# SBUF tiles laid out in four groups instead of three in a graph layer on one core

## The diff under test

Only the order of the allocations changes; no instruction is added, removed or moved. Counted from the sizes, with addresses taken modulo 128 bytes, the tiles before stood in three groups at 0, 96 and 64 (the last holding `W2T`); now they stand in four, at 0 (`H`, `HT`), 96 (`x_hi`, `wide`, `gy`, `W1T`, now `kT_hi`/`kT_lo`), 64 (`W2T`, now `x1T_hi`/`x1T_lo`) and 32 (`MT`, `Wv`). The address of the weights less that of the moving operand, modulo 128 bytes:

| product | weights, moving | before | after |
|---|---|---|---|
| g | wide, HT | 96 | 96 |
| kT | MT, x1T | 0 | 96 |
| S (scores) | x1T, kT | 0 | 96 |
| z | gy, W1T | 0 | 0 |
| m1, m2 | H, x or gy | 32 | 32 |
| y2 | HT, wide | 32 | 32 |
| y1 | wide, W2T | 32 | 32 |
| v | x1T, Wv | 32 | 32 |

```diff
         y2, x1, result = sb("y2", [P, NB, D]), sb("x1", [P, NB, D]), sb("result", [P, NB, D])
-        x1T_hi, x1T_lo = sb("x1T_hi", [P, DB, N], F32R), sb("x1T_lo", [P, DB, N], F32R)
         kT = sb("kT", [P, DB, N])
-        kT_hi, kT_lo = sb("kT_hi", [P, DB, N], F32R), sb("kT_lo", [P, DB, N], F32R)
-        MT_hi, MT_lo = sb("MT_hi", [P, DB, D], F32R), sb("MT_lo", [P, DB, D], F32R)
         v = sb("v", [P, 2, BANK])
...
         W1T_hi, W1T_lo = sb("W1T_hi", [P, DB, HID], F32R), sb("W1T_lo", [P, DB, HID], F32R)
-        Wv_hi, Wv_lo = sb("Wv_hi", [P, DB, D], F32R), sb("Wv_lo", [P, DB, D], F32R)
+        kT_hi, kT_lo = sb("kT_hi", [P, DB, N], F32R), sb("kT_lo", [P, DB, N], F32R)
         degree, inv_count, inv_degree = sb("degree", [P, NB]), sb("inv_count", [P, NB]), sb("inv_degree", [P, NB])
         w_sum, w_masked, p_col = sb("w_sum", [P, NB]), sb("w_masked", [P, NB]), sb("p_col", [P, NB])
+        x1T_hi, x1T_lo = sb("x1T_hi", [P, DB, N], F32R), sb("x1T_lo", [P, DB, N], F32R)
         W2T_hi, W2T_lo = sb("W2T_hi", [P, HB, D], F32R), sb("W2T_lo", [P, HB, D], F32R)
+        varp = [sb(f"varp{n}", [P, 4]) for n in range(3)]
+        rstd = [sb(f"rstd{n}", [P, 4]) for n in range(3)]
+        MT_hi, MT_lo = sb("MT_hi", [P, DB, D], F32R), sb("MT_lo", [P, DB, D], F32R)
+        Wv_hi, Wv_lo = sb("Wv_hi", [P, DB, D], F32R), sb("Wv_lo", [P, DB, D], F32R)
...
-        varp = [sb(f"varp{n}", [P, 4]) for n in range(3)]
-        rstd = [sb(f"rstd{n}", [P, 4]) for n in range(3)]
```

## The program it belongs to

```python
H = (adj != 0); w = adj[0]                        # per graph: 512 x 512, and its first row
Dn = 1 / (H @ w); Be = 1 / H.sum(axis=0)
conv(x, W, b) = Dn * (H @ (Be * (H.T @ (x @ W.T)))) + b
h  = layer_norm(relu(conv(x, W1, b1)), gamma, beta)      # 256 -> 512
x1 = _layernorm(x + conv(h, W2, b2) + x)                 # 512 -> 256
q, k = split(x1 @ Wqk); v = x1 @ Wv
wt = mask * rowsum(q * (adj @ (k * mask))) / 16
out = _layernorm(x1 + softmax(wt) * v)
```

## Where the time went without the edit

| | before |
|---|---|
| median of 3 runs | 677.35 us |
| profiled execution: its own time / its span | 675.92 / 673.9 us |
| granted clock of TensorE | 0.993 |
| PE busy (matmul) | 651.1 us, 97% |
| PEld busy (weight load) | 596.3 us, 88% |
| DVE / ACT / POOL busy | 86% / 52% / 31% |
| chain that ended last: PE's share | 87% |

### One profiled run, no edit

The page is one execution under the profiler, slowest core; times in us unless marked ns, Lnnn a source line. Parts: engine busy times, 40 slices in busy tenths (PEclk is TensorE's granted clock), DMA queues, the critical chain, the costliest instruction groups (busy, mean ns, idle before and its releaser), DMA issues.

```text
span 673.9 us, 11894 instructions
## 1 busy us (share of the span) xinstructions
PE 651.1 (97%) x4382; PEld 596.3 (88%) x4382; DVE 580.9 (86%) x1561; ACT 350.1 (52%) x683; POOL 206.8 (31%) x183
## 2 busy tenths in 40 slices
PE   8979999999999999999999999999999999999992
PEld 7778999989899899989989998998989899898871
DVE  5878899898898988889898888989888998988586
ACT  5554546555554755555474555647455465645321
POOL 0244233332513324251332424133242323323201
PEclk9999999999999999999999999999999999999997
DMA  8743331332333124233322423232143323100001
GB/s 298 135 125 53 105 79 48 94 95 64 79 111 79 48 74 113 66 79 106 68 62 63 114 75 79 83 91 63 64 107 82 78 61 98 32 1 33 1 1 62
DMA packets 75770, 53.43 MB, mean 79 GB/s; under 512 B 45248, under 2 KB 62528, under 8 KB 75712
## 3 DMA queue, kind: packets, MB, share of 16 engines
q1 hardware_dynamic: 75712, 52.66, 29.4%
HBM read 36.34 MB, written 8.39 MB: 66 GB/s over the span
## 4 chain that ended last, share of the span: by engine, by line
PE 87%; DVE 3%; ACT 2%; POOL 1%; issue 0%; POOLq 0%; ACTq 0%
PE bank L319 17%; PE bank L432 12%; PE bank L443 12%; PE bank L363 11%; PE bank L347 9%; PE bank L338 8%; PE bank L414 6%; PE bank L403 6%; PE bank L382 3%; PE bank L373 2%; PE bank L386 1%; POOL gy L1263 1%; DVE stats L854 1%; ACT HT L604 0%; DVE wide L903 0%
## 5 line engine op out<-in xcount | busy, mean ns | idle before, releaser
L443 PE MATMUL bank<-W2T_hi,wide 128*128 128x256 f32 x512 | 93.7, 281 | 0.0
L627 ACT ACTIVATE r<-z 128x512 f32<-128x512 f32 x64 | 40.3, 630 | 98.8 <-DVE z L850 98.4
L1244 POOL TENSOR_TENSOR varp<-moments,eps_col 128x4 f32<-128x4 f32 x48 | 10.0, 209 | 265.8 <-DVE moments L863 265.8
L363 PE MATMUL bank<-W1T_hi,gy 128*128 128x512 f32 x256 | 81.7, 390 | 1.5 <-ACT gy L637 1.5
L443 PEld LDWEIGHTS bank<-W2T_hi,wide 128*128 128x128 f32 x512 | 79.9, 190 | 1.1 <-issue 0.4
L619 ACT ACTIVATE wide<-bank,Be 128x256 fp32r<-128x256 f32 x128 | 53.7, 471 | 42.4 <-PE bank L319 40.5
L838 DVE SCALAR_TENSOR_TENSOR wide<-bank,Be,wide 128x256 fp32r<-128x256 f32 x128 | 54.0, 473 | 24.9 <-ACT wide L619 24.9
L1263 POOL TENSOR_TENSOR gy<-y,gy 128x512 fp32r<-128x512 f32 x32 | 42.4, 1327 | 99.3 <-ACT gy L663 99.3
L443 PE MATMUL bank<-W2T_lo,wide 128*128 128x256 f32 x256 | 71.9, 281 | 0.0
L319 PE MATMUL bank<-gy,H 128*128 128x256 f32 x512 | 62.9, 281 | 3.1 <-POOL gy L1263 3.1
L319 PEld LDWEIGHTS bank<-gy,H 128*128 128x128 f32 x512 | 61.3, 189 | 3.4 <-issue 3.4
(11 more groups left out here) (141 smaller groups left out, 1621.0 us busy)
## 6 DMA issues: line engine op xcount, KB each, us to landing
adj_raw<-in_adj_dram SPq DMA_DIRECT2D x15, 1024.0 KB, 5.6
x_raw<-in_x_dram SPq DMA_DIRECT2D x16, 512.0 KB, 3.9
out_dram<-result SPq DMA_DIRECT2D x15, 512.0 KB, 3.2
row<-in_adj_dram SPq DMA_DIRECT2D x16, 256.0 KB, 3.8
maskrow<-in_nodemask_dram SPq DMA_DIRECT2D x16, 256.0 KB, 3.3
adj_raw<-in_adj_dram SPq DMA_DIRECT2D x4, 256.0 KB, 4.7
y<-in_L_gnn_W_dram SPq DMA_DIRECT2D x1, 512.0 KB, 7.8
v<-in_L_gnn_W_dram SPq DMA_DIRECT2D x1, 512.0 KB, 11.0
```

The source lines that it names most:

```text
L363: last = pe.matmul(bank[z_bank[c]][:, :], g[:, d, cols(c)], w[:, d, :], start=(d == 0 and g is gy_hi and w is W1T_hi), stop=(d == DB - 1 a ...
L443: last = pe.matmul(bank[y1_banks(b)[c // 2]][:, cols(c % 2, D)], s[:, k, cols(c)], w[:, k, :], start=(k == 0 and s is rT_hi and w is W2T_h ...
L627: act.activation(r[:, c, :], z[:, c, :], ACT.Relu).then_inc(r_ready, 1)
```

## A guess before measuring

The prediction took TensorE, matmuls laid end to end, to bound the kernel where the change acts. 36 matmuls x 6.4 ns = 0.23 us a graph, over 15.5 graphs 3.6 us, made 677.35 + 3.6 = 680.9 us, range 673.5 to 682.5.

## On the chip

New time over old: 0.9956, so close to no change.

| | before | after |
|---|---|---|
| median of 9 runs each | 676.54 us (675.53 to 678.95) | 674.56 us (672.72 to 675.79) |
| ratio to before, 95% interval | 1 | 0.9956 (0.9941 to 0.9970) |
| profiled execution: own time / span | 675.92 / 673.9 us | 674.87 / 672.8 us |
| PE busy / PEld busy | 651.1 / 596.3 us | 649.4 / 593.7 us |

The kernel became faster by 0.44%, 3.0 us by the ratio. A forecast of slower had the wrong sign.

What follows compares the result with a forecast made beforehand.

Steps and rivals of the forecast that it cites:

- forecast of slower: Whole kernel: the time was forecast to rise from 677.35 to 680.9 us; chance of slower 0.48.
- the sum: kT and scores: 36 matmuls x 6.4 ns = 0.23 us a graph, over 15.5 graphs 3.6 us, added to 677.35.
- TensorE bounds the kernel and only the distance between matmuls can change the time: Mid-run chain: matmuls end to end, none added or moved; time changes only if matmul distance depends on operands' places in SBUF.
- The offset that g (H m1) has is the worse one: kT and scores: they receive g's 96-byte offset, at which g is about 6.4 ns a matmul slower than those near 227.
- stood near 227 at offset 0: Scores, z and kT, with equal offsets: 226.7, 227.9 and 230.8 ns a matmul, kT's with its first wait in it.
- 0.23 was forecast: kT and scores: 24 + 12 = 36 matmuls a graph x 6.4 ns = 0.23 us, all on the chain.
- That the effect ends with the two products whose offset changes: kT and scores: only their 36 matmuls a graph were priced, at 0.23 us; v and y1 were given no term.
- The way to a faster kernel that was named: kT and scores: equal offsets collide, any shift frees them, 226.7 to 213.3 ns, 7.5 us off, 669.9 us; chance of faster 0.24.
- The observation that y2 (H m2) ran at 114 and v at 118 ns at the same offset: y2 and v, 32-byte offset: two speeds at one offset, so g's speed may come from its own tiles or place.
- no change: Whole kernel: the change may be worth nothing and the time stays at 677.4 us; chance of within 0.2% 0.28.

## Afterwards

### Why the prediction was wrong

The main cause of the measured gain: a run of matmuls of 256 columns settles into one of two steady spacings, 113.4 or 117.7 ns from one matmul to the next, at the same addresses, and which one is decided where the stage ahead hands over to it. The change gave kT and S a new offset, the address of the weights less that of the moving operand (0 before, 192 bytes after, modulo 256). This altered how kT hands over to v (x1 Wv) and how S hands over to y1 (r W2), and both stages fell into the shorter spacing: v 2.83 to 2.74 us a graph, y1 5.65 to 5.46. S itself lost 0.07. The net of 0.21 us a graph, over 14 to 15 graphs, agrees with the 3.0 us measured.

The measured 674.56 us lies inside the stated range of 673.5 to 682.5 us, but by luck: it came about in two stages that the sum did not hold. Point by point:

- TensorE bounds the kernel and only the distance between matmuls can change the time: held. The chain is matmuls end to end in both profiles. But the distance was said to depend on where a matmul's own two operands lie, and in v and y1 it changed with the stage ahead.
- The offset that g (H m1) has is the worse one, by 6.4 ns a matmul of 512 columns: the sign held for S alone, and the size was too large. S went from 5.44 / 24 = 226.7 to 5.51 / 24 = 229.6 ns, 2.9 ns, and does not take g's even 233 but repeats 229, 232, 226. kT kept 2.77 us. It had not stood near 227 at offset 0 either, as was read: without its first interval its matmuls averaged 230.9 ns before. So the two products cost 0.07 us a graph where 0.23 was forecast. Nor is 233 ns the price of g's offset alone: in graph 1 of the changed kernel g itself repeated 229, 232, 226 and took 3.66 us, in the graphs behind it 3.73, at the same offset.
- That the effect ends with the two products whose offset changes: this step failed, and it turned the sign. The sum counted the 36 matmuls of S and kT and put v and y1 at nothing, without a reason given. With kT alone at the new offset v was 2.74 us and y1 5.66; with S alone there, v was 2.83 and y1 5.46. With both back at offset 0 in the new layout, v and y1 were back at 2.83 and 5.66 and the time at 0.9996 of before (0.9982 to 1.0010); with both at the new offset in the old order of large tiles they were 2.75 and 5.46 and the time 0.9938 (0.9919 to 0.9957).
- The way to a faster kernel that was named, equal offsets colliding and any shift freeing S and kT down to 213 ns: it did not happen, S became slower.
- The observation that y2 (H m2) ran at 114 and v at 118 ns at the same offset was used for "no change" only. It was the clue: the same offset goes with two spacings because the stages ahead differ (g ahead of y2, kT ahead of v). The trace of the kernel before holds a plainer one: in graph 0, where y1 waits for operands at its start, its last 37 matmuls stand (37.41 - 33.33) / 36 = 0.1133 us apart, at the addresses at which every later graph has 117.7 ns. The first and the last of them in the timeline:

```profile
33.33 0.39 PE L443 MATMUL bank<-W2T_hi,wide 128*128 128x256 f32 x2
...
37.41 0.28 PE L443 MATMUL bank<-W2T_hi,wide 128*128 128x256 f32 x1
```

That the hand-over decides, and not the addresses of y1 alone, is shown by putting seven, eight or nine extra matmuls ahead of y1 in the old layout: y1 took 5.47, 5.66 and 5.46 us. The lead of the first weight load over its matmul was 228, 223 and 233 ns. In another such kernel, with eight extra matmuls whose moving operand lay 192 bytes modulo 256 from y1's first weights, the lead was 228 or 229 ns and y1 stayed at 5.66. So a long lead was not enough there. Whether it was the place of that operand that kept the longer spacing is not shown, as no other number of matmuls was run with it; and what in the engine locks the spacing stays open.

### What to carry to other kernels

Where TensorE is the bound and weight loads and matmuls run end to end, divide each stage's time by its matmuls in both profiles: a change of layout or order can move the spacing of the next stage, which it does not touch. Before a price is put on an address offset, look for stages of the same shape and offset with different spacings, and for one stage with different spacings in different rounds of the loop; if there are any, the offset alone does not set it. Such gains are small (4 ns of 118 here) and hang on what stands ahead, so they have to be measured again after every edit near them.

### What the runs showed of the hardware that was not expected

- Two steady spacings at one set of addresses: 256 columns at 113.4 or 117.7 ns. In y1 the spacing was kept from the sixth matmul or so to the last of 48, and the stage's time was the same to 1 ns in nearly every graph of a run. In the changed kernel y2 of graph 0 ran at the longer spacing (3.77 us), and y2 of every later graph up to the second to last at the shorter (3.65). The granted clock had just been at the lower of its two levels, but with seven extra matmuls further on in the program the same stage took 3.77 us behind a clock of 1.00.
- One matmul more or less ahead of the stage changes it: with seven, eight and nine extra matmuls ahead of y1, y1 took 5.47, 5.66 and 5.46 us.
- The Trainium skill (TensorE: Matmul & The Clock Gate, Step-by-step: what each phase is for) says that TensorE reads weights and moving operand through two independent ports, so that loading the next weights takes no read bandwidth from the running matmul. The runs here differ in a small way, and the measurement decides: with nothing but addresses changed, S went from 226.7 to 229.6 ns a matmul. Of eight extra matmuls with the same weights, those with a moving operand at offset 0 settled at 226 to 227 ns, those with one at offset 192 at 229, 232 and 226 in turn. So the two reads are not indifferent to each other's place; what couples them is not shown.
